# Two attentions: the copy of the turned maxima shared by ScalarE and VectorE, its product first in its step

## The edit

ScalarE copies the rows of the even heads alone, right after the first exponential of the step. VectorE copies those of the odd heads, as the first thing in its step, and counts them in a semaphore of its own. TensorE waits for that one ahead of the group's second score and ahead of reusing the ring's banks. In the ring's order `mx` now stands first in its step, ahead of the looks; the opening keeps its order.

```diff
@@ -675,8 +675,9 @@
 
         through_dve = [(u, "dve") for u in look_at[s]]
 
-        cut = through[0] + 2 if s == -1 else len(through_dve)
-        return through_dve[:cut] + at_step[s] + through_dve[cut:]
+        cut = through[0] + 2 if s == -1 else 0
+        mx_jobs = [entry for entry in at_step[s] if entry[0][0] == "mx"]
+        return through_dve[:cut] + mx_jobs + through_dve[cut:] + [entry for entry in at_step[s] if entry not in mx_jobs]
 
     order = [job for s in range(-1, STEPS) for job in through_ring(s)]
     assert [j for j in order if j[0][0] == "mx"] == [(("mx", n), "act") for n in range(NGR)]
@@ -687,9 +688,23 @@
     for i, entry in enumerate(through_ring(-1)):
         opening += [entry] + more_fills[len(more_fills) * i // len(through_ring(-1)):len(more_fills) * (i + 1) // len(through_ring(-1))]
 
+    odd_copied = ph.sem("odd_copied")
+
     def ring_of(job):
 
         return fill if job in fill.number else jobs
+
+    def copy_largest(copy, n, odd):
+
+        it, g = groups[n]
+        rows = slice(MAX_ROW[odd], MAX_ROW[odd] + D)
+        return copy(it.qpack[rows, g * HG + odd:(g + 1) * HG:2, :], jobs.two_banks(("mx", n))[rows])
+
+    def ring_free(pe, job):
+        jobs.bank_free(pe, job)
+        before = jobs.number[job] - len(jobs.banks)
+        if before >= 0 and jobs.order[before][0][0] == "mx":
+            pe.wait_ge(odd_copied, jobs.order[before][0][1] + 1)
 
     def sums_step(n):
 
@@ -827,11 +842,7 @@
                     nc.scalar.activation(dst[0:ROWS, 8 * c + hh, 0:T], bank[0:ROWS, 0:T], ACT.Copy if kind == "q" else ACT.Identity,
                                          bias=bias).then_inc(mine.taken["act"], 1)
                 else:
-                    it, g = groups[job[1]]
-                    for odd in range(2):
-                        rows = slice(MAX_ROW[odd], MAX_ROW[odd] + D)
-                        ins = nc.scalar.activation(it.qpack[rows, g * HG + odd:(g + 1) * HG:2, :], jobs.two_banks(job)[rows], ACT.Copy)
-                    ins.then_inc(jobs.taken["act"], 1)
+                    copy_largest(lambda out, src: nc.scalar.activation(out, src, ACT.Copy), job[1], 0).then_inc(jobs.taken["act"], 1)
 
             def take_sums(n):
                 act.wait_ge(av_mm, first_step[n + 1])
@@ -855,10 +866,14 @@
                         act.wait_ge(av_mm, (i - PROBS) // HG + 1)
                     nc.scalar.activation(prob[0:rows, i % PROBS, q0:T], ps[0:rows, SCORE_BANK + i % S2_RING, q0:T],
                                          ACT.Exp, scale=SCALE).then_inc(exp_done, 1)
+                    for job, _ in at_step[s]:
+                        if job[0] == "mx" and m == 0:
+                            take(job)
                 if kt == LAG - 1 and n:
                     take_sums(n - 1)
                 for job, _ in at_step[s]:
-                    take(job)
+                    if job[0] != "mx":
+                        take(job)
             act.wait_ge(av_mm, STEPS)
             act.wait_ge(normed, NGR - 1)
             for at in range(0, T, TAIL_HALF):
@@ -885,6 +900,10 @@
                         dve.wait_ge(max_split, 5 * (n - MAXES + 1))
                     nc.vector.tensor_reduce(mxc[:, n % MAXES], mx[:, n % MAXES, :, 0:len(it.lchunks)], AX_X, ALU.max).then_inc(largest_done, 1)
 
+            def odd_of_largest(n):
+                dve.wait_ge(*jobs.made_at(("mx", n)))
+                copy_largest(nc.vector.tensor_copy, n, 1).then_inc(odd_copied, 1)
+
             def invert(n):
                 dve.wait_ge(den_in, 16 * HG * (n + 1))
                 nc.vector.reciprocal(den[:], den[:]).then_inc(inverted, 1)
@@ -892,10 +911,15 @@
             for job, who in opening:
                 if job[0] == "look":
                     largest(job)
+                elif job[0] == "mx":
+                    odd_of_largest(job[1])
                 elif who == "dve":
                     dve.wait_ge(*fill.made_at(job))
                     split.remainder(dve, unit_of[job], fill.bank(job)).then_inc(fill.taken["dve"], 1)
             for s in range(STEPS):
+                for job, _ in at_step[s]:
+                    if job[0] == "mx":
+                        odd_of_largest(job[1])
                 for job in look_at[s]:
                     largest(job)
                 for n in range(NGR - 1):
@@ -944,7 +968,7 @@
                     elif kind in it.placed and not it.causal and (qt, ch) == (0, 0):
                         for h in (g * HG + first, g * HG + first + 1):
                             pe.wait_ge(*fill.taken_at(("place", it, h // 8, kind, h % 8)))
-                jobs.bank_free(pe, job)
+                ring_free(pe, job)
                 for t, to in tiles:
                     for odd in range(2):
                         h, rows = g * HG + first + odd, slice(64 * odd, 64 * odd + LEADING * D)
@@ -968,6 +992,8 @@
                             pe.wait_ge(*setup["ones_in"])
                             pe.wait_ge(it.packed[kind, g // 2, REST], PACKED[REST])
                     pe.wait_ge(*jobs.taken_at(("mx", n)))
+                if kt == 0 and m == 1:
+                    pe.wait_ge(odd_copied, n + 1)
                 if i == 0:
                     for job, _ in fills[-len(FILL_BANKS):]:
                         pe.wait_ge(*fill.taken_at(job))
@@ -1010,7 +1036,7 @@
                     look(job)
                     return
                 mine = ring_of(job)
-                mine.bank_free(pe, job)
+                ring_free(pe, job) if mine is jobs else mine.bank_free(pe, job)
                 bank = mine.bank(job)
                 if job[0] == "k" or job[0] == "v":
                     pe.wait_ge(*beside[job[1]]["loaded"])
@@ -1047,7 +1073,7 @@
             for s in range(STEPS):
 
                 between = [job for job, _ in through_ring(s)]
-                early = between[:max(0, len(between) - max(2, len(at_step[s])))]
+                early = between[:max(0, len(between) - max(2, sum(job[0] != "mx" for job, _ in at_step[s])))]
                 lead = LEAD_SCORES if between else 2
                 for m in range(lead):
                     score(s, m)
```

## What the kernel has to compute

```
x = x + L0_xattn(layernorm(x), ctx)   # causal self attention plus cross attention, 16 heads of 16
x = x + L0_ffn(layernorm(x))          # two layers of local attention and feed-forward
x = x + L1_xattn(layernorm(x), ctx)   # cross attention, 16 heads of 16, 1601 keys
x = x + L1_ffn(layernorm(x))          # experts
# an attention, for each head (512 queries, scale 1/4):
att = softmax(q @ k.T * scale)        # the row's maximum is taken off ahead of the exponential
y   = att @ v
```

## The kernel as it stood

| | before |
|---|---|
| median of 3 runs | 881.85 us (881.03 to 883.44) |
| profiled execution | 876.45 us |
| its span on the slowest core | 874.9 us |
| TensorE matmul busy | 778.2 us (89%) |
| VectorE busy | 457.8 us (52%) |
| ScalarE busy | 470.8 us (54%) |
| GpSimd busy | 165.0 us (19%) |

### Profiler output for the unedited kernel

One profiled execution on the slowest core, in us unless ns is written; L12 is line 12 of the kernel. 1 busy time (PEld: TensorE's weight loads), 2 busy tenths in 40 slices (PEclk: granted clock), 3 DMA queues, 4 the chain that ended last, 5 costly groups with the idle time before them and its releaser, 6 DMA issues. The chain is left out here.

```text
span 874.9 us, 16374 instructions; the slowest of 8 cores (866.2 to 874.9 us)
## 1 busy us (share of the span) xinstructions
PE 778.2 (89%) x4891; PEld 378.8 (43%) x4891; DVE 457.8 (52%) x785; ACT 470.8 (54%) x1010; POOL 165.0 (19%) x233
## 2 busy tenths in 40 slices
PE   6889988989988989898998998988799999996998
PEld 3444323223233344456655565643222222243898
DVE  3268675865661036765355355337887876005221
ACT  4446866777668823444445246233378888951221
POOL 5430111321301104221040240120100101103200
PEclk9989999999999989999999999999999999999999
DMA  6998200101002119000000000059300255007000
GB/s 150 144 182 139 22 30 15 54 30 29 13 3 84 53 36 290 7 1 1 1 1 1 1 1 1 1 90 152 51 1 1 15 194 206 15 1 206 12 1 13
DMA packets 55025, 49.21 MB, mean 56 GB/s; under 512 B 22313, under 2 KB 46014, under 8 KB 54942
## 3 DMA queue, kind: packets, MB, share of 16 engines
q1 hardware_dynamic: 54942, 48.16, 24.7%
HBM read 40.48 MB, written 6.05 MB: 53 GB/s over the span
## 5 line engine op out<-in xcount | busy, mean ns | idle before, releaser
L881 DVE TENSOR_REDUCE first_mx<-first_ps 128x2 f32<-128x1024 f32 (+4 forms) x136 | 144.2, 1096 | 64.4 <-PE first_ps L951 41.3
L856 ACT ACTIVATE first_prob<-first_ps 128x512 f32<-128x512 f32 (+4 forms) x272 | 135.1, 563 | 41.4 <-PE first_ps L977 30.1
L881 DVE TENSOR_REDUCE last_mx<-last_ps 128x2 f32<-128x1024 f32 (+1 forms) x104 | 117.2, 1180 | 26.2 <-PE last_ps L951 25.7
L856 ACT ACTIVATE last_prob<-last_ps 128x512 f32<-128x512 f32 (+1 forms) x208 | 111.9, 597 | 26.7 <-PE last_ps L977 25.7
L977 PE MATMUL first_ps<-first_cross_qpack,first_cross_kpack 112*128 112x512 bf16 (+1 forms) x208 | 64.7, 384 | 5.3 <-ACT first_prob L856 4.1
L977 PE MATMUL last_ps<-last_late_qpack,last_late_kpack 112*128 112x512 bf16 (+1 forms) x208 | 65.0, 384 | 4.4 <-ACT last_prob L856 3.6
L992 PE MATMUL last_ps<-last_prob,all_late_vals 128*17 128x512 f32 (+3 forms) x536 | 57.5, 502 | 0.8 <-ACT last_work L840 0.8
L992 PE MATMUL first_ps<-first_prob,first_cross_vals 128*17 128x512 f32 (+2 forms) x496 | 56.5, 529 | 0.7 <-ACT first_work L840 0.6
L951 PE MATMUL first_ps<-first_cross_kpack,first_cross_qpack 48*128 48x512 bf16 (+1 forms) x256 | 36.9, 339 | 12.5 <-DVE first_mx L881 7.4
L1935 PE MATMUL local_ps<-local_hnT,local_w 128*128 128x256 f32 (+1 forms) x192 | 46.3, 392 | 1.7 <-DVE local_hnT L1767 1.1
L1595 ACT ACTIVATE local_prob<-local_ps,local_nmx 128x256 f32<-128x256 f32 (+1 forms) x64 | 28.0, 447 | 34.7 <-DVE local_nmx L1669 34.5
(11 more groups left out here) (334 smaller groups left out, 1271.6 us busy)
## 6 DMA issues: line engine op xcount, KB each, us to landing
tail_w<-in_L_ffn_W SPq DMA_DIRECT2D x8, 1024.0 KB, 10.3
first_cross_kpack<-cross_kspill SPq DMA_DIRECT2D x24, 200.1 KB, 6.3
last_late_kpack<-late_kspill SPq DMA_DIRECT2D x24, 200.1 KB, 7.6
moe_w<-in_L_ffn_W SPq DMA_DIRECT2D x8, 512.0 KB, 7.5
local_w<-in_L_ffn_w SPq DMA_DIRECT2D x2, 1364.0 KB
late_kspill<-first_beside_parts SPq DMA_DIRECT2D x6, 300.8 KB, 3.0
first_work<-first_den_spill SPq DMA_DIRECT2D x28, 64.0 KB, 2.1
first_cross_qpack<-cross_qspill SPq DMA_DIRECT2D x24, 64.0 KB, 5.0
```

The lines of the kernel that those rows point to most:

```text
L856: nc.scalar.activation(prob[0:rows, i % PROBS, q0:T], ps[0:rows, SCORE_BANK + i % S2_RING, q0:T], ACT.Exp, scale=SCALE).then_inc(exp_done, 1)
L881: nc.vector.tensor_reduce(out, src, AX_X, ALU.max).then_inc(jobs.taken["dve"], 1)
```

## Measured

The kernel now needs 0.53% less time.

The changed kernel takes 875.66 us (median of 12 runs) against 880.54 us for the kernel before in 12 runs. The ratio is 0.9947, 95% interval 0.9927 to 0.9967: faster by 4.7 us (2.9 to 6.4 us). The profiled pair doesn't show it (spans of the slowest core 874.9 us before, 876.3 us after), because the stretches in which TensorE's clock was granted at half differ from core to core. Ratios and their intervals leave out runs in which a whole die ran at a lower clock, while the medians are over all runs, so a ratio is not the quotient of two medians.

What follows compares the result with a forecast made beforehand. The prediction took TensorE to set the pace in both attentions, its waits on ScalarE's exponentials being the largest group. From 881.85, less 6.4 beside looks, plus 2.4 at the lone products, it got 877.9: 878 us, range 872 to 884.

Steps and rivals of the forecast that it cites:

- ScalarE is rid of 1.02 us of copying per group: In both attentions, ScalarE's two copies of a group's turned maxima cost 2.04 us; the change takes one, 1.02 us, off it.
- 1.1 had been forecast: VectorE's new copy of turned maxima was estimated at about 1.1 us, from its reduce of 1024 columns.
- 0.8 us from each product beside looks: At eight products beside looks, 0.4 to 1.2 us back from each, 0.8 likely: about 6.4 us.
- The earlier place of the product: Beside looks, the change asks for the product of turned maxima about 2.4 us earlier in its step.
- the one forecast in detail: Steps from 695.75 to 708.98 us: GpSimd finishes the parts at 702.53, so the early product waits about 0.3 us.
- the waits for exponentials TensorE's largest group: In the steps, TensorE's waits on ScalarE's exponentials were called its largest group: 8.9 us in the first attention, 3.6 in the second.
- The loss at the lone products: In each attention's last group, ScalarE idles some 2 us and is spared 1.02: about 1.2 us lost each, 2.4 together.
- The rival, that the blocking wait of ScalarE outweighs the rest: Mid-step wait stalls exponentials in all ten steps about 0.5 us beyond the saving: 887 us; slower by over 0.3% 0.15.

## Afterwards

### Why the prediction was right in direction and range, and where its sizes were off

The forecast was 878 us, in 872 to 884, from 881.85. A group of four heads needs the maxima of its queries turned by a product on TensorE and copied out of PSUM. Eight of these products stand in a step beside looks, the blocks of scores made ahead for a later group's maxima. From each of these 0.8 us was to come back, 6.4 together. Two stand alone in their step, and 1.2 us was to be lost at each. Measured were 875.66 us against 880.54 (ratio 0.9947, interval 0.9927 to 0.9967).

**The main cause: ScalarE is rid of 1.02 us of copying per group.** TensorE waited (1.01 us at the second such product of the second attention) for exponentials that stood behind two copies of 2.04 us. With the work split between ScalarE and VectorE, and the product and ScalarE's copy in their old places, the kernel took 875.64 us beside 881.24 for the kernel before (ratio 0.9929, interval 0.9896 to 0.9962). Both attentions together took 354.13 us instead of 360.18, that is 6.05 us less, and TensorE's waits for exponentials fell from 12.5 to 4.5 us. Seven of the ten places gave 0.69 to 0.99 us each. In two of the other three this kernel also made a product of keys behind the turned maxima instead of ahead of them. ScalarE waited 1.16 and 0.99 us for it there and the gain was lost again, so 6.05 is not the pure split's figure, and that one was not run. VectorE took the other half in idle time: its copy lasts 1.21 us, where 1.1 had been forecast.

The two durations agree with the Trainium skill, "VectorE: DVE Perf Modes", section "The TRN2 errata — SBUF-src ops pay a fixed extra latency per instruction": by its formulas for PSUM as source an estimate is (120 + 1024) / 0.96 = 1192 ns for VectorE and (172 + 1024) / 1.2 = 997 ns for ScalarE, against 1212 and 1016 ns in the trace.

**The step that was mis-sized: 0.8 us from each product beside looks.** They gave 4.1 us together, 0.5 each and not 0.8. The forecast carried one place over to all eight. In that place 0.66 came back; where the product falls in steps of the causal attention, two of three places gave nothing (10.34 us became 10.41, 10.62 became 10.68). TensorE's waits for exponentials, 1.33 and 0.81 us, are gone from both, but other waits took their place: 0.80 us for GpSimd in the first, and in the second 1.88 us for VectorE's maxima where it had been 1.04. The earlier place of the product, counted as part of the gain, is worth nothing: with it alone, and both copies on ScalarE, the eight places took 0.26 us more than before. At the one forecast in detail the product waits 0.80 us for GpSimd (0.3 had been forecast) and ScalarE stands 0.93 us in mid-step. The forecast also called the waits for exponentials TensorE's largest group. In the second attention they are (3.6 us, against 3.5 for VectorE's maxima), but in the steps of the first it waited 8.9 us for exponentials and 10.8 us for VectorE's maxima.

**A term that was left out: the openings.** The copy of an attention's first group stands ahead of its steps, and the change splits it too. The forecast counted only the ten products behind the openings. In the second attention the time from the end of that product to the first exponential fell from 4.96 to 4.14 us, 0.82 us less; in the first it stayed at 5.80.

**The loss at the lone products was seen with its cause, and its size was too high.** The forecast had ScalarE idle for some 2 us behind its first exponential; the trace shows 1.99. The net loss is 0.63 and 0.73 us, not 1.2 each. With ScalarE's copy put back to the step's end in these two places alone, the first attention's two steps went from 7.49 to 5.98 us (before 6.86) and the second's three from 9.85 to 8.22 (before 9.10): 3.1 us of the split's gain are lost at these two places. This agrees with the Trainium skill, "PSUM — Partial Sum Buffer", section "Engine vs sequencer instructions": ScalarE's queue is strictly in order, so a wait placed in it holds all that stands behind.

**The rival, that the blocking wait of ScalarE outweighs the rest,** holds for the order without the split: the kernel with the new order and both copies on ScalarE took 886.03 us (ratio 1.0034, 0.9996 to 1.0073, which alone doesn't exclude no change), its attentions 3.5 us more than before. This is not the forecast's stall of 0.5 us beyond the saving in all ten steps: 3.19 of it come from the two lone ones. The split's 6.05 less the order's 3.53 is 2.5, near the change's 2.81.

**A cost the forecast did not have: the clock.** Behind a single wait of TensorE of 1.67 or 1.89 us at a lone product the granted clock fell to 0.5 (1.2 GHz) for 3.4 us, in 22 of 32 such places in two profiles of the changed kernel, at 1.2 to 1.6 us each; in the kernel before, where no single wait there is over 1.22 us, in none of 16. With products of zeros in that wait none of 16 fell, but the kernel as a whole was not faster (880.80 us beside 878.65 for the changed kernel on the same chip). Seven of its cores had another stretch at half the clock, near the start of the second attention; the changed kernel has it too, on six of eight cores in one profile and two in the other, so it is not shown to come from the filling.

**What stays open.** Undisturbed, the attentions account for 2.8 and the second opening for 0.8 of the 4.7 us (interval 2.9 to 6.4; 4.5 us when measured again, interval 1.1 to 7.9). The remaining 1.1 us is within the interval. The low stretches behind the lone products should take some of the gain back, and how the low stretches of the rest of the program weigh on the slowest core the profiles, one or two for each kernel, can't tell.

### What to carry to other kernels

When a copy is moved to an idle engine, ask for its gain in every place by itself, and only where that engine's queue ended last. A blocking wait put into the middle of an in-order queue has to be placed after the producer's turn: where the producer comes last in its step, the take belongs last too, and where it comes first, the take must come early or its buffer is held (with it at the end everywhere the kernel was 1.26% slower than the one before). An experiment that is to isolate one edit has to keep the order of all the work beside it: here one that also moved a product of keys lost its gain in just those two places. Two edits made in one change should be run apart: here one gave 6 us and the other cost 3.5.

### What the runs showed of the hardware

- Single idle waits of TensorE of about two microseconds, in work that had run at the full clock, were followed by half the clock: behind waits of 1.67 and 1.89 us in 22 of 32 places, and behind 35 of 48 waits of 1.34 to 2.09 us in the first attention of the kernel in which ScalarE's copy stood at the step's end everywhere, so that the banks were held. Nearly all lasted 3.4 us (three of the 35 lasted 6.8), and at the lone products a fall cost 1.2 to 1.6 us, nearly as much as the wait.
- Filling such a wait with products of zeros kept the clock up there (0 of 16 places), but the slowest core's time did not fall (ratios to the kernel before 0.9979 against 0.9949, intervals overlapping), and the mean span of the eight cores stayed the same (871.1 against 870.9 us).
- ScalarE and VectorE read different rows of the same two banks at once (699.50 and 699.51 us) without slowing each other: 1.02 us and 1.21 us, as long as when each copied alone (1.02 us, and 1.20 us at 187.11 us in the kernel with the late copy).
